# Selective scan on one core: B is spread over the partitions by one fp32 matmul instead of a matmul of three bf16 parts

## The edit

B is no longer cut into bf16 parts. `front` makes one copy fewer, `split`, `middle` and `split_low` are gone with their waits, and `spread_b` multiplies the fp32 rows of B in `crow` (16 rows) by an fp32 `sel`. `crow` has four buffers instead of two. The weights' setup before the scan uses one tile `a_neg` in place.

```diff
-        crow = [sb(f"crow{i}", [2 * B * N, LINE]) for i in range(2)]
+        crow = [sb(f"crow{i}", [2 * B * N, LINE]) for i in range(4)]
...
-        bc3 = [sb(f"bc3_{i}", [3 * NBC, LINE], BF16) for i in range(4)]
-        rest = sb("rest", [2 * NBC, LINE])
...
-        sel = sb("sel", [3 * NBC, N, B, DD], BF16)
+        sel = sb("sel", [B * N, N, B, DD])
...
                 def step_size(it, q, j):
                     if j == 0:
                         pe.wait_ge(dt_ready, s + 1)
-                        pe.wait_ge(bc_rest, s + 1)
...
                     if n == 0:
-                        pe.wait_ge(bc_ready, at(it, q) + 1)
+                        pe.wait_ge(crow_ready, at(it, q) + 1)
...
                     pe.matmul(bbank[:, 0:LINE], sel[:, n].rearrange("r b d -> r (b d)"),
-                              bc3[q % 4][:, :], start=True, stop=True).then_inc(b_ready, 1)
+                              crow[q % 4][0:B * N, :], start=True, stop=True).then_inc(b_ready, 1)
...
                 def front(it, q):
-                    act.activation(bc3[q % 4][0:NBC, :], pbank[0:NBC, 0:LINE], ACT.Copy).then_inc(bc_hi, 1)
-                    if later(s, 2):
-                        act.wait_ge(c_written, s * 16 - 16)
-                    act.activation(crow[q % 2][:, :], pbank[0:2 * B * N, 0:LINE], ACT.Copy).then_inc(crow_ready, 1)
+                    if later(s, 4):
+                        act.wait_ge(c_written, s * 16 - 48)
+                    act.activation(crow[q % 4][:, :], pbank[0:2 * B * N, 0:LINE], ACT.Copy).then_inc(crow_ready, 1)
                     act.activation(dts[NBC:XR, :], pbank[NBC:XR, 0:LINE], ACT.Copy).then_inc(dt_ready, 1)
-
-                def middle(it, q):
-                    act.wait_ge(bc_rest, at(it, q) + 1)
-                    act.activation(bc3[q % 4][NBC:2 * NBC, :], rest[NBC:2 * NBC, :], ACT.Copy).then_inc(bc_mid, 1)
...
-                def split(it, q):
-                    dve.wait_ge(bc_hi, at(it, q) + 1)
-                    dve.wait_ge(crow_ready, at(it, q) + 1)
-                    dve.tensor_tensor(rest[NBC:2 * NBC, :], pbank[0:NBC, 0:LINE], bc3[q % 4][0:NBC, :],
-                                      ALU.subtract).then_inc(bc_rest, 1)
-
-                def split_low(it, q):
-                    dve.wait_ge(bc_mid, at(it, q) + 1)
-                    dve.tensor_tensor(bc3[q % 4][2 * NBC:3 * NBC, :], rest[NBC:2 * NBC, :],
-                                      bc3[q % 4][NBC:2 * NBC, :], ALU.subtract).then_inc(bc_ready, 1)
...
-                        if two and n == 4:
-                            split(*two)
-                        if two and n == 6:
-                            split_low(*two)
```

More of the change, by code:

```diff
@@ L1324, in scan_phase @@
         a_neg = sb("a_neg", [128, K * NJ, N])
-        a_exp = sb("a_exp", [128, K * NJ, N])
         ds_t = sb("ds_t", [128, K * NJ])
@@ L1350, in _ @@
                                    base=0, pattern=[[-1, 128]], channel_multiplier=1).then_inc(w_set, 1)
[L1352 to L1359, removed]
+                pool.affine_select(out=sel[:, :, :, :], in_=sel[:, :, :, :], compare_op=ALU.not_equal,
+                                   fill=1.0, base=0, pattern=[[-1, N], [-N, B], [0, DD]],
+                                   channel_multiplier=1).then_inc(w_set, 1)
             @block.sync
@@ L1376, in _ @@
                                      dt_projs_b.rearrange("(o k) (j p) -> o (k j) p", o=1, p=DD)).then_inc(w_in, 16)
-                        sp.dma_start(a_exp[rows, :, :],
+                        sp.dma_start(a_neg[rows, :, :],
                                      A_logs.rearrange("k (j p) n -> p (k j) n", p=DD)).then_inc(w_in, 16)
@@ L1386, in _ @@
                 act.preload_act_table_set("natural_log_exp_and_others")
-                act.activation(a_exp[:, :, :], a_exp[:, :, :], ACT.Exp).then_inc(w_exp, 1)
+                act.activation(a_neg[:, :, :], a_neg[:, :, :], ACT.Exp).then_inc(w_exp, 1)
                 act.wait_ge(w_one, 1)
@@ L1403, in _ @@
                 dve.tensor_scalar(ln_one[:, 1:2], ln_one[:, 0:1], -1.0, None, ALU.mult)
-                dve.tensor_scalar(a_neg[:, :, :], a_exp[:, :, :], -1.0, None, ALU.mult)
+                dve.tensor_scalar(a_neg[:, :, :], a_neg[:, :, :], -1.0, None, ALU.mult)
                 dve.tensor_reduce(dsum[:, :], ds_t[:, :].rearrange("p (k j) -> p j k", j=NJ),
@@ L1435, in scan_phase @@
         y_out = [sem(f"y_out{i}") for i in range(2)]
-        xp_done, dt_ready, bc_hi, bc_rest, bc_mid, bc_ready = map(
-            sem, ("xp_done", "dt_ready", "bc_hi", "bc_rest", "bc_mid", "bc_ready"))
+        xp_done, dt_ready = map(sem, ("xp_done", "dt_ready"))
         dt_done, dt_taken, soft_ready, delta_ready, du_ready = map(
@@ L1506, in c_spread @@
                         wait(c_in[q % 2], c_loads(it, q))
-                    sp.dma_start(c_rows[slot], crow[q % 2][B * N:2 * B * N, :]).then_inc(c_written, 16)
+                    sp.dma_start(c_rows[slot], crow[q % 4][B * N:2 * B * N, :]).then_inc(c_written, 16)
                     wait(c_written, s * 16 + 16)
@@ L1708, in _ @@
                 front(0, 0)
-                middle(0, 0)
                 for j in range(NJ):
@@ L1721, in _ @@
                 starts(0, 0, 0)
-                middle(0, 1)
                 for j in range(NJ):
@@ L1752, in step @@
                             take(*two, n - 5)
-                        if two and n == 5:
-                            middle(*two)
                         if two and n == 7:
@@ L1900, in step @@
                 def step(it, q, last, before):
-                    two = ahead(it, q, 2, last)
                     for n in range(N):
@@ L1914, in step @@
                             take_y(*before, 1)
-                split(0, 0)
-                split_low(0, 0)
                 dve.wait_ge(ready, turn + 1)
-                split(0, 1)
-                split_low(0, 1)
                 pairs(dve, step)
```

## What the kernel has to compute

```python
xs = jnp.concatenate([x2, jnp.flip(x2, axis=-1)], axis=1)
x_dbl = jnp.einsum('bkdl,kcd->bkcl', xs, x_proj_w)
dts, Bsx, Csx = jnp.split(x_dbl, [R, R + N], axis=2)      # R = 12, N = 8
dts = jnp.einsum('bkrl,kdr->bkdl', dts, dt_projs_w)
A = -jnp.exp(A_logs)
...
delta = jax.nn.softplus(delta + delta_bias)
def step(h, inp):
    d, ut, bt, ct = inp
    h = jnp.exp(d[..., None] * A) * h + (d * ut)[..., None] * bt[:, :, None, :]
    y = jnp.einsum('bkdn,bkn->bkd', h, ct)
    return (h, y)
```

## Where the time went without the edit

| quantity | value |
|---|---|
| median of three executions | 22734.47 us (22717.95 to 22749.61) |
| the profiled execution, its own time | 22712.34 us |
| its span in the profile | 22710.6 us |
| granted TensorE clock, mean over the span | 0.884 of full speed |
| VectorE busy | 18963.9 us (84%) |
| TensorE busy (matmuls) | 17960.7 us (79%) |
| GpSimd busy | 14509.1 us (64%) |
| ScalarE busy | 12197.1 us (54%) |

### Profiler output for the unedited kernel

The page is one execution under the profiler, slowest core; times in us unless marked ns, Lnnn a source line. Parts: engine busy times, 40 slices in busy tenths (PEclk is TensorE's granted clock), DMA queues, the critical chain, the costliest instruction groups (busy, mean ns, idle before and its releaser), DMA issues. The chain is left out here.

```text
span 22710.6 us, 270891 instructions
## 1 busy us (share of the span) xinstructions
PE 17960.7 (79%) x76616; PEld 9224.0 (41%) x76616; DVE 18963.9 (84%) x22819; ACT 12197.1 (54%) x25209; POOL 14509.1 (64%) x6461
## 2 busy tenths in 40 slices
PE   3999999989877777777777777777777777777777
PEld 2666666656433333332333332333333333333355
DVE  6777777764889999998998888999999888998966
ACT  1333333322137777666666665666666566666633
POOL 1222222212038888887888888888888888888832
PEclk9999999999988888888888888888888888888889
DMA  5000000025742222224444433233233343444367
GB/s 114 27 27 27 27 27 27 27 84 195 174 122 70 74 76 75 66 71 84 91 83 85 90 79 87 80 93 93 84 89 92 74 90 80 90 85 84 81 197 209
DMA packets 1862698, 1946.59 MB, mean 86 GB/s; under 512 B 1378877, under 2 KB 1700479, under 8 KB 1811073
## 3 DMA queue, kind: packets, MB, share of 16 engines
q1 hardware_dynamic: 1836800, 1819.19, 33.2%
q0 software_dynamic: 24576, 113.27, 1.3%
HBM read 1412.67 MB, written 519.64 MB: 85 GB/s over the span
## 5 line engine op out<-in xcount | busy, mean ns | idle before, releaser
L1586 PE MATMUL ybank<-prod,ident 128*128 128x384 f32 x18432 | 8379.2, 593 | 908.3 <-DVE yt L1897 898.5
L1828 POOL TENSOR_TENSOR prod<-state,cb 128x1152 f32<-128x1152 f32 x3072 | 7662.0, 2494 | 1723.0 <-DVE state L1886 1689.7
L1886 DVE TENSOR_TENSOR_SCAN state<-decay,carry,drive_b 128x1154 f32<-128x1154 f32 x3072 | 8036.8, 2616 | 422.2 <-DVE drive_b L1869 380.6
L1586 PEld LDWEIGHTS ybank<-prod,ident 128*128 128x128 f32 x18432 | 3990.0, 230 | 4730.3 <-issue 1711.6
L1676 ACT ACTIVATE decay<-delta,a_neg 128x384 f32<-128x384 f32 x9216 | 4959.4, 601 | 29.0 <-POOL delta L1798 23.1
L1869 DVE TENSOR_TENSOR drive_b<-du,bbank 128x1155 f32<-128x1155 f32 x3072 | 4195.5, 1366 | 417.7 <-issue 65.5
L1686 ACT ACTIVATE du<-carry 128x2 f32<-128x2 f32 x3072 | 631.1, 205 | 4050.6 <-DVE drive_b L1869 3884.1
L1577 PE MATMUL bbank<-bc,sel 96*128 96x384 bf16 x3072 | 1148.4, 374 | 1823.7 <-DVE drive_b L1869 1823.4
L343 POOL TENSOR_TENSOR a_centred<-a_xin,a_mean 96x3072 f32<-96x3072 f32 x48 | 323.9, 6749 | 3446.2 <-DMA a_xin<-x 3446.2
L1567 PE MATMUL pbank<-dts,dtw 25*128 25x384 f32 x2304 | 1177.9, 594 | 912.9 <-ACT relu L1641 879.9
L1577 PEld LDWEIGHTS bbank<-bc,sel 96*128 96x128 bf16 x3072 | 313.5, 102 | 3423.5 <-DVE drive_b L1869 2881.4
(11 more groups left out here) (163 smaller groups left out, 26383.4 us busy)
## 6 DMA issues: line engine op xcount, KB each, us to landing
cb<-c_rows SPq DMA_DIRECT2D x768, 768.0 KB, 8.0
u<-xc SPq DMA_DIRECT2D x96, 2304.0 KB, 18.9
ysum<-yt SPq DMA_DIRECT2D x96, 2304.0 KB, 10.8
yt<-ysum SPq DMA_DIRECT2D x72, 2304.0 KB, 21.6
c_rows<-xf SPq DMA_DIRECT2D x144, 480.0 KB, 12.8
s_xt<-x SPq DMA_DIRECT2D x12, 4608.0 KB, 29.1
a_xin<-x SPq DMA_DIRECT2D x48, 1152.0 KB, 6.9
x<-a_xin SPq DMA_DIRECT2D x48, 1152.0 KB, 5.6
```

The source lines that it names most:

```text
L1586: mm = pe.matmul(ybank[:, j, 0:LINE], ident[:, :], prod[n % 4][:, j, :], start=n == 0, stop=n == N - 1)
L1828: pool.tensor_tensor(prod[n % 4][:, :, :], state[n % 4][:, :, 0:LINE], cb[q % 2][:, n:n + 1, :].broadcast_to([128, NJ, LINE]), ALU.mult).t ...
L1886: sc = dve.tensor_tensor_scan(out=h, data0=a, data1=d, initial=carry[:, n, first:first + 1], op0=ALU.mult, op1=ALU.add)
```

## Measured

Run time went down by 2.3%.

The changed kernel takes 22,213.1 us (median; 22,199.78 to 22,233.6) against 22,739.4 us for the kernel before, timed beside it: a ratio of 0.9768, with a 95% interval of 0.9753 to 0.9782. That is 526 us less, inside the predicted range (21,450 to 22,500 us), but 463 us above the predicted 21,750 us. The profiled execution took 22,204.52 us, its span is 22,202.6 us, 508 us shorter than that of before.

A forecast was written before the change was run, and what follows sets the result against it. The prediction took VectorE to set the scan phase's pace: removing about 1,195 us would give 21,540 us, and some 210 us given back by the fp32 spread made 21,750 us, range 21,450 to 22,500 us.

The forecast's parts named there:

- ScalarE's two small copies: On ScalarE, the change removes two small copies; the forecast counted their saving as nothing.
- VectorE sets the step, and everything in its order counts: Scan phase: in-order VectorE sets the pace, so removing 949.5 us in 12,000 us saves 3.1 us a step.
- GpSimd, with 34.1 us of work in a step, would still fit: In each scan step, GpSimd's 34.1 us of work would fit under the 36.2 us left after the saving.
- the 1,195 us: VectorE's claimed saving over 384 steps from low part, wait for ScalarE's middle part and subtraction; alone it would give 21,540 us.
- The fp32 spread gives back 0.6 us a step: Near a step's end, slow spreads for state 7 and the next state 0 hold VectorE, costing some 210 us.
- TensorE would have 36.1 us of matmuls in a step: TensorE's matmuls, with the fp32 spread, would fill 36.1 us of a 36.2 us step, partly at half clock.
- the clock may stay up: On TensorE, fewer gaps between matmuls might keep the clock from falling to half; no size of its own given.
- The term of 6.5 us for the fp32 spread: TensorE's added matmul time: two fp32 records of 594 ns against one bf16 of 374 ns, 0.81 us a state.
- The other side: Half clock holds, 6.5 us of matmuls delay VectorE: step grows 3.4 us, about 24,040 us; chance of slower 0.11.

## Looking back

### Why the prediction was right on the direction and the range, and too hopeful by 463 us

The main cause of the measured 526 us is that VectorE, which sets the step, no longer does the two subtractions and no longer waits for ScalarE's middle part. The chip shows this twice. With the spread by fp32 in both kernels, taking the split away brought the time from 23,469 to 22,213 us, 1,256 us less. With a bf16 spread in both (of three parts with the split, of one rounded part without it), it brought it from 22,730 to 21,970 us, 760 us less. The price of the fp32 spread is then 243 us without the split (21,970 to 22,213). The 1,256 us are not VectorE's rows alone: TensorE's lateness shrank too (the y additions' wait for it from 605 to 342 us, the drives' from 272 to 166 us). ScalarE's two small copies, which the forecast counted as nothing, went with the split in both comparisons; no run took them away alone.

- *VectorE sets the step, and everything in its order counts: 949.5 us in 12,000, 1,195 us in all.* Right, as a gross saving. The whole scan phase of before has 1,193 us for these operations and the wait; some 39 us of it are waits at the starts of the four directions, which the changed kernel has elsewhere. That GpSimd, with 34.1 us of work in a step, would still fit also held: with 2.6 us a step taken off it, the changed kernel took 22,222 us against 22,213.
- *The step that failed: the 1,195 us were taken as the net saving of VectorE's side, and only TensorE was asked for a price.* With a bf16 spread the saving is 760 us, so some 430 us of the gross saving are given back without any fp32 spread; this is most of the 463 us, and some 30 us are the spread's price above the forecast. The profile of that kernel shows where: scans that wait for the drive just before them, 196 us more; y additions that wait for TensorE, 88 us more; drives that wait for a spread, 78 us; idle time ahead of state 0 that no wait explains, 57 us more. The largest of these could have been read before: scans stood 0.26 us behind their drive in the four states with nothing in between, and 0.04 us behind the operation that was to be removed; two states of 384 steps at 0.22 us are 169 us.
- *The fp32 spread gives back 0.6 us a step, 210 us.* The size was about right: 243 us measured (0.6 us in each of 384 steps would be 230 us, and the forecast wrote 210). The place was not, so the size is in part luck. The forecast put it at the spreads for state 7 and for the next state 0, behind projections that wait for ScalarE and GpSimd. It came as y additions at state 2 that wait for the last sums of the step before (183 us of it), and as drives that wait for the spread bank (88 us), by the timeline mostly at states 4 and 5. With the projection moved behind the sums in TensorE's order, the kernel took 22,439 us: the first wait fell from 342 to 94 us and the second rose from 166 to 717 us, so both come from one full queue.
- *TensorE would have 36.1 us of matmuls in a step, part of it at half clock, and with fewer gaps the clock may stay up.* It has 32.4 us (10,235.76 us in 315.75 steps), and the clock did rise, from 0.86 to 0.89 in the same stretch. The term of 6.5 us for the fp32 spread was too large, because it added two records of 594 ns that overlap: the 25-row matmul of before is busy for 1,177.9 us in 1,152 pairs, 1.02 us a pair. The spread's pair took 0.98 us (2,997.9 us in 3,072 pairs) against 0.37 us of the bf16 one, 4.8 us more a step. TensorE's busy time as a whole grew by 1,070 us on the two pages, 2.8 us a step. The Trainium skill ("FP8 and Floating Point Precision", TensorE Precision Notes) gives a true fp32 matmul four passes through the array. This case agrees in the direction only: 2,998 us busy with the spread after against 1,148 us before is 2.6 times, not four.
- *The other side: if the half clock holds, the step grows by 3.4 us.* It did not hold in the changed kernel. With the split left in place it largely did at the end of the step: in the third direction the granted clock is 0.54 and 0.60 (of 2.4 GHz) over two states where the changed kernel has 0.93 and 0.84, TensorE's queue runs behind, and the same fp32 spread costs 738 us instead of 243. That TensorE has less idle time ahead of that place in the changed kernel (matmuls fill 85% of state 6 on average, 54% with the split left in) is what the traces show beside the clock. The Trainium skill ("TensorE: Matmul & The Clock Gate", What's actually happening) says that the default is the half clock and that activity releases it. The stretches here agree: with the split left in, a state with matmuls in 2.30 of 4.37 us is followed by 0.50 over two states that matmuls fill, and the full clock returns 1.3 us behind them. That the clock alone makes the difference of 495 us was not tested, since no run held it fixed.

### What to carry to other kernels

When an operation is taken out of the engine that sets the pace, subtract what it hides as well as what it costs: here 1,193 us of removed rows were worth 760 us even with a cheap bf16 spread, because a scan and the drive that it waits for moved together, and waits that the longer step had covered came out. Look also at the next full queue: swapping two items in it moved 249 us out of one wait and 551 us into another. A price that is measured in one version (738 us for the fp32 spread) need not hold in a neighbouring one (243 us).

### What the runs showed of the hardware

- A scan on VectorE that waits for the drive directly before it starts 0.26 us after that one's end; with `split` or `split_low` between the two it starts 0.03 to 0.04 us after that one. A drive that waits in the same way for the scan directly before it starts 0.13 us after its end. The Trainium skill ("VectorE: DVE Perf Modes", The DRAIN you can't avoid) reports copies for which a semaphore after each costs nothing. Here each instruction also waits for the one before it, and the scans' waits on the drive are 574 us over the changed kernel, in 2,108 waits; no run left such a wait out.
- `split_low` on VectorE and the first of GpSimd's three multiplications into `du` are longer beside each other. In the 376 steps in which `split_low` ran beside GpSimd's work it took 1,298 ns; the other 8 times, at the starts of the directions with nothing of GpSimd's beside it, it took 550 ns:

```profile
L1856 DVE TENSOR_TENSOR bc<-rest,bc x384: 549/1293/1384, 6572.0 to 21577.6; 32x384 bf16<-32x384 f32 x192
```

The first multiplication took 1,323 ns where the image is read by rows and 1,513 ns where it is read by columns; the other two, with no `split_low` beside them, took 996 and 1,185 ns, and without the split all three take about that. So the two engines appear to slow each other down there. By these figures, as an estimate, 280 of the 492.6 us of `split_low` (376 times 748 ns) came from GpSimd beside it; no run moved it away from GpSimd's work.
